# State products in 64-row and 64-column pieces, and three moves in VectorE's queue, in a fused scan-and-FFN layer

### Which function is being tuned?

```python
scores = einsum('bcin,bcjn->bcij', Cc, Bc)
att = scores[..., None] * decay * dtc                    # causal, per head
y_intra = einsum('bcijh,bcjhp->bcihp', att, xc)
states = einsum('bcln,bclh,bclhp->bchpn', Bc, dtc * decay_to_end, xc)
new = carry * chunk_decay + states                       # from chunk to chunk
y_inter = einsum('bcln,bclh,bchpn->bclhp', Cc, exp(cum), prev_states)
y = y_intra + y_inter + D * x
```

### What does the change do?

The state products become one product for each head, with 64 stationary columns that write partitions 0 to 63 (even heads) or 64 to 127 (odd heads). The carried part becomes one product for each head over 64 rows, rows 0 to 63 for even heads and 64 to 127 for odd ones, and the zero half of `ce` and `c2` goes. The outputs of a tile are laid out anew on its two banks: even heads and the new state on one, odd heads on the other; the state products now come first in TensorE's queue. The skip addition becomes two instructions, the state addition one. In VectorE's queue tile 0's FFN grid moves ahead of the last output of the half, the x scales move ahead of the low part of u, and tile 2's grid moves ahead of the step sizes' last part.

```diff
-        c2 = arena[:, part + part // 2:2 * part].rearrange("p (o i) -> p o i", o=2)
+        c2 = arena[:, part + part // 2:part + part // 2 + BLOCK]
-        ce = sb("ce", [P, 2, PAIRS, 2, P])
+        ce = sb("ce", [P, 2, PAIRS, P])
...
-            job("y", t)
-            job("state", t)
+            job("y", t, 0)
+            job("y", t, 1)
...
             def scan_out(at, h, t):
                 first = h == 0 and t == 0
-                b = bank.of("y", t)
+                even, odd = bank.of("y", t, 0), bank.of("y", t, 1)
                 pe.wait_ge(*xdt_done.at(at, t))
-                pe.wait_ge(*att_done.at(at, t))
-                pe.wait_ge(*bank.emptied(at, "y", t))
+                pe.wait_ge(*bw_done.at(at, t))
+                pe.wait_ge(*bank.emptied(at, "y", t, 0))
+                for m in range(HEADS):
+                    c0 = (PAIRS + m // 2) * P
+                    nc.tensor.matmul(banks[even][m % 2 * STATE:(m % 2 + 1) * STATE, c0:c0 + P],
+                                     bw[:, t % 2, m], xdt[:, t % 2, m], start=True, stop=True)
+                pe.wait_ge(*bank.emptied(at, "y", t, 1))
                 if not first:
                     pe.wait_ge(*ce_done.at(at, t))
                     pe.wait_ge(*state_done.at(*before_tile(at, t)))
-                for c in range(PAIRS):
-                    if not first:
-                        nc.tensor.matmul(banks[b][:, 2 * c * P:2 * (c + 1) * P], state[:, t % 2, c],
-                                         ce[:, t % 2, c].rearrange("p o i -> p (o i)"), start=True, stop=False)
-                    for m in range(2 * c, 2 * c + 2):
-                        mm = nc.tensor.matmul(banks[b][:, m * P:(m + 1) * P], xdt[:, t % 2, m], att[:, t % 2, m],
-                                              start=first, stop=first or m % 2 == 1)
-                mm.then_inc(bank.filled_sem[b], 1)
-                b = bank.of("state", t)
-                pe.wait_ge(*bw_done.at(at, t))
-                pe.wait_ge(*bank.emptied(at, "state", t))
-                for c in range(PAIRS):
-                    two = slice(2 * c, 2 * c + 2)
-                    mm = nc.tensor.matmul(banks[b][:, 2 * c * P:2 * (c + 1) * P],
-                                          bw[:, t % 2, two].rearrange("p o n -> p (o n)"),
-                                          xdt[:, t % 2, two].rearrange("p o i -> p (o i)"), start=True, stop=True)
-                mm.then_inc(bank.filled_sem[b], 1)
+                    for m in range(HEADS):
+                        rows = slice(m % 2 * STATE, (m % 2 + 1) * STATE)
+                        nc.tensor.matmul(banks[odd if m % 2 else even][:, m // 2 * P:(m // 2 + 1) * P],
+                                         state[rows, t % 2, m // 2], ce[rows, t % 2, m // 2], start=(m < 2), stop=False)
+                pe.wait_ge(*att_done.at(at, t))
+                for m in (0, 2, 1, 3):
+                    b = odd if m % 2 else even
+                    mm = nc.tensor.matmul(banks[b][:, m // 2 * P:(m // 2 + 1) * P], xdt[:, t % 2, m], att[:, t % 2, m],
+                                          start=first and m < 2, stop=(m >= 2))
+                    if m >= 2:
+                        mm.then_inc(bank.filled_sem[b], 1)
...
             def with_skip(at, t):
...
-                dve.tensor_tensor(g[:, t % 2], banks[b][:, :].rearrange("p (h i) -> p h i", h=HEADS),
-                                  xd[:, :, t * P:(t + 1) * P], ALU.add).then_inc(yd_done.sem, 1)
+                for o, b in ((0, even), (1, odd)):
+                    ins = dve.tensor_tensor(g[:, t % 2, o::2], banks[b][:, 0:PAIRS * P].rearrange("p (c i) -> p c i", c=PAIRS),
+                                            xd[:, o::2, t * P:(t + 1) * P], ALU.add)
+                ins.then_inc(yd_done.sem, 1)
...
             def carry_on(at, h, t):
...
-                for odd, rows in ((0, slice(0, STATE)), (1, slice(STATE, P))):
...
-                        ins = dve.tensor_tensor(state[rows, (t + 1) % 2], psum[rows, :, odd], kept[rows], ALU.add)
+                    ins = dve.tensor_tensor(state[:, (t + 1) % 2], psum, kept[:, :, :], ALU.add)
...
                 with_skip(at, 1)
                 carry_on(at, h, 1)
                 if more:
+                    x_scales(nxt)
                     rest(nxt, "u", u2t, u2t_hi_done, u2t_done, bank.filled(at, "z", ZT - 1))
                 rms(at, 0)
                 if more:
-                    x_scales(nxt)
                     steps_in(nxt)
                 output(at, h, 0)
+                h_to_grid(at, 2)
                 if more:
                     steps_out(nxt)
                     x_to_grid(nxt)
                     steps_end(nxt, other)
-                h_to_grid(at, 2)
...
                     scan_operands(nxt, other, 0)
+                    h_to_grid(nxt, 0)
                 rms(at, 3)
                 output(at, h, 3)
-                if more:
-                    h_to_grid(nxt, 0)
```

More of the change, by code:

```diff
@@ L385, in build @@
         sums_set = sem("sums_set")
-        c2_zero = sem("c2_zero")
+        weights_moved = sem("weights_moved")
         waited = sem("waited")
@@ L487, in build @@
             for name, by in (("seg", decay_done), ("cum", carry_done), ("xtok", xdt_done), ("score", bw_done),
-                             ("sumsq", rq_done), ("out", out_done), ("y", yd_done), ("state", state_done)):
+                             ("sumsq", rq_done), ("out", out_done)):
                 bank.read_by[name, t] = (by, t)
+            bank.read_by["y", t, 0] = (state_done, t)
+            bank.read_by["y", t, 1] = (yd_done, t)
         def blocks(eng, body):
@@ L540, in move_c @@
                 sp.wait_ge(*scm_done.at(at.plus(-1)))
-                sp.dma_start(c2[0:STATE, 0, :], xc[h][STATE:P, XT - 1, :]).then_inc(c_moved.sem, 16)
-                sp.dma_start(c2[STATE:P, 1, :], xc[h][STATE:P, XT - 1, :]).then_inc(c_moved.sem, 16)
-            sp.wait_ge(c2_zero, 1)
+                sp.dma_start(c2[0:STATE, :], xc[h][STATE:P, XT - 1, :]).then_inc(c_moved.sem, 16)
+                sp.dma_start(c2[STATE:P, :], xc[h][STATE:P, XT - 1, :]).then_inc(c_moved.sem, 16)
+            sp.wait_ge(weights_moved, 1)
             move_c(start, 0)
@@ L679, in scan_in @@
                 nc.tensor.transpose(banks[b][:, 0:P], xc[h][:, XT - 1, cols], ident[:, :])
-                nc.tensor.matmul(banks[b][:, P:2 * P], xc[h][0:STATE, XT - 1, cols], c2[0:STATE, 0, cols],
+                nc.tensor.matmul(banks[b][:, P:2 * P], xc[h][0:STATE, XT - 1, cols], c2[0:STATE, cols],
                                  start=True, stop=True).then_inc(bank.filled_sem[b], 1)
@@ L1089, in _ @@
             pool.wait_ge(moved[1], reads[1])
-            pool.memset(c2[:, :, :], 0.0).then_inc(c2_zero, 1)
+            pool.sem_inc(weights_moved, 1)
             def h_over_scale(at, t):
@@ L1124, in attend @@
                 place, last = two_before(at, t)
-                pool.wait_ge(*bank.filled(place, "state", last))
+                pool.wait_ge(*bank.filled(place, "y", last, 1))
                 pool.tensor_tensor(att[:, t % 2], decay[:, t], scm[:, t % 2].unsqueeze(1).broadcast_to((P, HEADS, P)),
@@ L1129, in attend @@
                 pool.wait_ge(*c_moved.at(at))
-                pool.tensor_tensor(ce[:, t % 2], carry[:, t].unsqueeze(2).broadcast_to((P, PAIRS, 2, P)),
-                                   c2[:, :, t * P:(t + 1) * P].unsqueeze(1).broadcast_to((P, PAIRS, 2, P)),
+                pool.tensor_tensor(ce[:, t % 2], carry[:, t],
+                                   c2[:, t * P:(t + 1) * P].unsqueeze(1).broadcast_to((P, PAIRS, P)),
                                    ALU.mult).then_inc(ce_done.sem, 1)
@@ L1442, in scan_operands @@
                 place, last = two_before(at, t)
-                dve.wait_ge(*bank.filled(place, "state", last))
+                dve.wait_ge(*bank.filled(place, "y", last, 1))
                 dve.tensor_tensor(xdt[:, t % 2], banks[b][:, :].rearrange("p (h i) -> p h i", h=HEADS),
@@ L1453, in with_skip @@
             def with_skip(at, t):
-                b = bank.of("y", t)
-                dve.wait_ge(*bank.filled(at, "y", t))
+                even, odd = bank.of("y", t, 0), bank.of("y", t, 1)
+                dve.wait_ge(*bank.filled(at, "y", t, 0))
+                dve.wait_ge(*bank.filled(at, "y", t, 1))
                 dve.wait_ge(*xd_done.at(at))
@@ L1460, in with_skip @@
                 dve.wait_ge(*gsq_done.at(place, last))
-                dve.tensor_tensor(g[:, t % 2], banks[b][:, :].rearrange("p (h i) -> p h i", h=HEADS),
-                                  xd[:, :, t * P:(t + 1) * P], ALU.add).then_inc(yd_done.sem, 1)
+                for o, b in ((0, even), (1, odd)):
+                    ins = dve.tensor_tensor(g[:, t % 2, o::2], banks[b][:, 0:PAIRS * P].rearrange("p (c i) -> p c i", c=PAIRS),
+                                            xd[:, o::2, t * P:(t + 1) * P], ALU.add)
+                ins.then_inc(yd_done.sem, 1)
```

(15 more changed lines are left out.)

### What did one profiled run look like?

How to read it: one execution, slowest core, us unless ns; L and a number is a source line. 1 busy time by engine, 2 the same in 40 slices (tenths; PEclk the granted TensorE clock), 3 DMA queues, 4 the chain that set the end, 5 groups by cost and what they waited for, 6 DMA issues and landing times.

```text
span 2561.0 us, 42756 instructions
## 1 busy us (share of the span) xinstructions
PE 2374.6 (93%) x13186; PEld 2019.9 (79%) x13186; DVE 2099.8 (82%) x3782; ACT 1419.0 (55%) x2996; POOL 1436.7 (56%) x1285
## 2 busy tenths in 40 slices
PE   0599999999999999999999999999999999999998
PEld 0488788788878888888788878888888788878887
DVE  7788787887888898788897888898788888888884
ACT  0455556555656546656556555646556655556653
POOL 1056555565555566565566555556565566555555
PEclk9899999999999999999999999999999999999999
DMA  2000000000000000000000000000000000000000
GB/s 77 13 5 17 23 22 23 5 21 19 21 23 21 6 22 17 23 22 23 5 22 19 21 23 22 14 13 17 23 22 23 13 13 21 19 23 22 21 5 17
DMA packets 44438, 49.92 MB, mean 19 GB/s; under 512 B 3820, under 2 KB 39408, under 8 KB 44144
## 3 DMA queue, kind: packets, MB, share of 16 engines
q1 hardware_dynamic: 42104, 45.82, 5.9%
q10 hardware_dynamic: 2040, 0.54, 0.1%
HBM read 21.19 MB, written 16.78 MB: 15 GB/s over the span
## 4 chain that ended last, share of the span: by engine, by line
PE 60%; DVE 17%; issue 10%; ACT 7%; POOL 1%; DVEq 1%; ACTq 0%; POOLq 0%
PE bank L604 13%; PE bank L727 10%; PE bank L619 10%; PE bank L736 7%; DVE xcs L1406 6%; PE bank L694 3%; PE bank L697 2%; PE bank L705 2%; PE bank L591 2%; PE bank L717 2%; ACT L905 2%; DVE xv L1227 1%; ACT xqt_hi L839 1%; PE bank L643 1%; ACT arena L905 1%
## 5 line engine op out<-in xcount | busy, mean ns | idle before, releaser
L1406 DVE SCALAR_TENSOR_TENSOR xcs<-xraw,cw,xcs 128x512 f32<-128x512 f32 x480 | 415.9, 920 | 4.1 <-ACT xcs L875 3.1
L727 PE MATMUL bank<-wdown_t,ht 128*128 128x256 f32 (+1 forms) x1536 | 379.8, 389 | 14.2 <-DVE less_sum L1391 12.5
L619 PE MATMUL bank<-wgu_hi,xqt_hi 128*128 128x352 f32 x1024 | 347.8, 340 | 6.5 <-ACT arena L909 3.8
L727 PEld LDWEIGHTS bank<-wdown_t,ht 128*128 128x128 f32 (+1 forms) x1536 | 273.5, 189 | 96.7 <-issue 67.4
L619 PE MATMUL bank<-wgu_hi,xqt_lo 128*128 128x352 f32 x1024 | 331.1, 323 | 0.0
L619 PE MATMUL bank<-wgu_lo,xqt_hi 128*128 128x352 f32 x1024 | 331.0, 323 | 0.0
L846 ACT ACTIVATE sg<-bank 128x352 f32<-128x352 f32 x256 | 113.4, 464 | 299.7 <-PE bank L619 298.8
L1111 POOL TENSOR_TENSOR g<-g,arena 128x512 f32<-128x512 f32 x128 | 184.4, 1441 | 147.6 <-DVE g L1461 147.6
L1095 POOL TENSOR_TENSOR hv<-hv,hrs 128x704 f32<-128x704 f32 x128 | 177.7, 1388 | 136.8 <-DVE hrs L1428 136.8
L736 PE MATMUL bank<-wout_t,g 128*128 128x256 f32 x1024 | 252.6, 389 | 0.0
L1116 POOL TENSOR_TENSOR gsq<-gsq 128x256 f32<-128x256 f32 x128 | 105.3, 823 | 261.4 <-ACT gsq L925 261.3
(11 more groups left out here) (194 smaller groups left out, 5968.9 us busy)
## 6 DMA issues: line engine op xcount, KB each, us to landing
u_in<-in_L_attn_u SPq DMA_DIRECT2D x32, 512.0 KB, 3.5
out<-u_in SPq DMA_DIRECT2D x32, 512.0 KB, 2.9
arena<-xcs SPq DMA_DIRECT2D x64, 128.0 KB, 2.4
arena<-in_L_attn_in_proj_w SPq DMA_DIRECT2D x1, 1152.0 KB
hv<-in_L_ffn_w_down SPq DMA_DIRECT2D x1, 704.0 KB
arena<-in_L_ffn_w_gate SPq DMA_DIRECT2D x1, 640.0 KB
arena<-in_L_ffn_w_up SPq DMA_DIRECT2D x1, 640.0 KB
g<-in_L_attn_out_proj_w SPq DMA_DIRECT2D x1, 512.0 KB
```

The source lines that it names most:

```text
L619: mm = nc.tensor.matmul(banks[b][:, 0:FH], x[:, k, t * P:(t + 1) * P], wt[:, k, c0:c0 + FH], start=(n == 0), stop=(n == 3 * KT - 1))
L727: nc.tensor.matmul(banks[b][:, DIM:2 * DIM], ht[0:w, t % 2, k, :], wdown_t[0:w, k, :], start=(k == 0), stop=(k == FT - 1))
L1406: dve.scalar_tensor_tensor(out=xc[h][:, m, :], in0=xraw[:, m, j:j + BLOCK], scalar=cw[:, m, j:j + 1], in1=xc[h][:, m, :], op0=ALU.mult, op ...
```

### How long did it take before?

| what | value |
|---|---|
| time, median of 3 runs | 2562.53 us (2561.56 to 2563.51) |
| the profiled execution: its own time, its span | 2562.72 us, 2561.0 us |
| TensorE matmuls (PE) busy | 2374.6 us, 93% |
| VectorE (DVE) busy | 2099.8 us, 82% |
| GpSimd (POOL), ScalarE (ACT) busy | 1436.7 us, 1419.0 us |
| granted TensorE clock, mean | 0.996 of full speed |
| chain that ended last, by engine | PE 60%, DVE 17%, issue 10%, ACT 7% |
| two halves in the middle (from 1187.9 and from 1263.4 us), 75.5 us each | PE busy 71.47 and 73.84 us, DVE 62.22 and 63.38 us |
| L1474, state addition, 64 partitions x 256, two for each tile | 417 ns each |
| L1461, skip addition, 128 x 512 | 681 ns |
| L1130, operand `ce` on GpSimd, 128 x 512 | 1449 ns |

### Did it help?

The kernel needs nearly the same time, 0.38% more.

The changed kernel takes 2572.33 us (median of 20 runs, 2562.64 to 2583.67); the kernel before 2562.14 us (20 runs, 2560.26 to 2563.51). The ratio is 1.0038, with a 95% interval of 1.0027 to 1.0049: 10 us slower. The runs of before lie within 3.3 us of each other, those of the change within 21 us, and its time goes with its clock: the three runs with a mean granted clock of 0.968 took 2578.69 to 2583.67 us, the three with 0.975 or 0.976 took 2562.64 to 2564.91 us. Before had 0.996.

A forecast was written before the change was run, and what follows sets the result against it. TensorE was taken to set the time, until VectorE's long stretch before the turn of the half takes over. Sum: 2562.5 - 30 (scan products) - 20 (grids) + 6 (x scales), about 2518 us, range 2465 to 2560.

The forecast's parts named there:

- The pieces: Scan products on TensorE: eight instructions per product take five steps as array halves overlap; 30 us let through of 50.
- The moves of the two grids: VectorE's queue: tile 0's grid runs in idle time before the loop's wrap, up to 1.4 us in 16 halves, 20 us.
- The x scales: VectorE's queue ahead of the low half of u, against 1.53 us to spare: charged 0.2 us per half, 6 us.
- the way named for a slower outcome: TensorE's array: halves do not overlap, shape changes drain it, 0.3 us for 128 tiles; near 2590 us, chance slower 0.13.

### Why was the prediction wrong?

Forecast were 2518 us with a range of 2465 to 2560; measured were 2572.33 us, 10 us slower than before. Two of the three terms were about right, in size and in mechanism, and the third was missed by a factor of twelve.

- The pieces. The prediction reckoned that both passes of a product share a half of the array, so that eight instructions need five steps, and that 30 us of the gain come through. With the pieces alone, all three moves in VectorE's queue undone, the kernel took 2528.9 us against 2561.6 us, 33 us less. Eight state instructions step 0.58 us instead of the 0.88 us that they need end to end, and the scan products of a tile 2.22 us instead of 2.73 us. The Trainium skill says in TensorEngine Tiling (Array Packing), section Tiling Modes, that tiles run independently and that a change of mode drains the engine; the steps agree with the first, and no run here shows a drain by itself.
- The moves of the two grids. Reckoned at 20 us, from a wait of 1.40 us for VectorE's work behind the loop's wrap. The kernel with pieces and grid moves, without the move of the x scales, took 2500.5 us, 28 us less than with the pieces alone, and TensorE's wait for u fell from 24.3 to 2.9 us. Which of the two moves does it was not tried.
- The x scales, the step that failed: "I charge 0.2 us per half, 6 us". Measured, this move costs 2572.3 - 2500.5 = 72 us beside the rest of the change, and 56 us (2617.5 against 2561.6) when it is the only change.

**The main cause of the measured slowdown** is this move: in VectorE's queue the x scales stand in front of the low part of u, for which TensorE waits at the step sizes. TensorE then idles about 1.4 us in every half, and behind 27 of 31 such waits the granted clock falls from 1.00 to 0.50, for 5.3 us on average. Those stretches cost the profiled run, the slowest of the 20, 71.5 us of full clock; its projections are 64 us and its step sizes 13 us longer than before. With the move undone and all else kept, the clock was 0.995 to 0.996 and the time 2500.5 us; with the wait kept but filled by useless products, the clock was 0.989 to 0.993 and the time 2521.2 us.

The charge failed on three counts. First, the x scales were charged against 1.53 us of VectorE's spare time, which ended when ScalarE's copy of u came. Only what fits before that copy was free, and the x scales, with 2.3 us in the old place, never did. The 1.53 us are also those of the second half of a sequence; in the first half of the same sequence it was 0.89 us before the change:

```profile
1228.40 1.29 DVE L1342 TENSOR_TENSOR u2t_lo<-bank,u2t_hi 128x512 fp32r<-128x512 f32 x2 [0.89 <-ACT u2t_hi L839]
```

Second, they grew in the new place, to 3.1 us in the first half of a sequence and 3.9 us in the second: two short operations ran beside GpSimd's instructions and took, in the second half shown, 0.80 and 1.29 us instead of 0.20 us. Third, and this is what weighs, the wait was priced as waiting alone. In the profiled executions with and without this move TensorE's idle time differs by only 14 us, since it waits less for VectorE and ScalarE at the turn of the half in exchange; its busy time, which the low clock lengthens, differs by 69 us. The clock had no term in the sum, because it was 0.996 in the profile before. And the way named for a slower outcome, that the halves of the array do not overlap and changes of shape drain it, was the wrong one: the pieces alone made the kernel 33 us faster, at a clock of 0.993 to 0.995.

### What carries over to other kernels?

On an engine that is nearly always busy, price a new wait by what follows it too: here 1.4 us of idling ahead of narrow products were followed by 5.3 us at half clock on average, and filling the idle time with useless work won back 51 us. Before an operation is moved forward in a queue, look for the engine that waits on the operation it now precedes, and compare its whole length in the new place, neighbours on other engines included, with the slack of that one. A change made of several parts is worth taking apart: two parts won 61 us together, and the third lost 72 us.

### What did the runs show of the hardware?

- A short wait can be enough to halve the clock, and not every one is. The wait of 1.40 us ahead of the transposes of u, 14 times in the kernel before, left the clock at 1.00; one of 1.2 to 1.6 us ahead of instructions of 8 and 4 columns was followed by 0.50 in 27 of 31 cases. In the kernel before with only the x scales moved, all 16 waits of 1.9 to 2.2 us there were followed by 0.50, and none of the 15 waits of 0.2 us. The narrow products without a wait kept the full clock in the kernel before.
- A fall does not need the narrow products. With the pieces alone 3 of 14 waits ahead of the transposes, of 1.68 to 1.89 us, were followed by 0.50, and those of 1.91 us were not. That the narrow products add to it is read from these cases; it was not tried by widening them.
- A kernel with such falls varies from run to run: its mean clock was 0.968 to 0.976 in 20 runs, with 21 us between the fastest and the slowest, against 3.3 us in the kernel before.
- VectorE's two operations on 64 elements with a scalar took 744 and 914 ns on average in the new place and 195 ns with the x scales put back. In the new place each of them ends within 0.1 us of an instruction of GpSimd, in all 31 places after the set-up; with the x scales put back GpSimd is idle beside both, in all 31. In the kernel before one of them runs beside a GpSimd operation on a single column (128x1) and still takes 195 ns. The Trainium skill says in SBUF — State Buffer, section SBUF: two separate sides, that the two engines share a pair of ports, which a GpSimd operation, or a VectorE operation of certain kinds, holds for its whole instruction; the rows agree with that, but no run here shows the port itself.
